# Attention and ternary feed-forward kernel: engine queue orders, weight plan, and the hand-over from attention to the output projection

### What is the reference?

```python
def attn(x, Wq, Wk, Wv, Wg, Wo):                 # x: 4 x 4096 x 1024, 8 heads of 128
    q = l2norm((x @ Wq).reshape(B, T, 8, 128));  k = l2norm((x @ Wk).reshape(B, T, 8, 128))
    v = (x @ Wv).reshape(B, T, 8, 128);          alpha = sigmoid(x @ Wg).reshape(B, T, 8, 128)
    # per step t: S = alpha_t[..., None] * S + k_t (outer) v_t ;  o_t = S^T q_t
    return o.reshape(B, T, 1024) @ Wo

def bitlinear(x, w, b):
    xq = act_quant(rmsnorm(x))       # 8 bit integers times a scale, per token
    wq = weight_quant(w)             # scale = 1 / mean|w|; clip(round(w * scale), -1, 1) / scale
    return einsum('bsd,fd->bsf', xq, wq) + b

x = layernorm(x + attn(x, Wq, Wk, Wv, Wg, Wo))
x = layernorm(x + bitlinear(gelu(bitlinear(x, w1, b1)), w2, b2))   # 1024 -> 4096 -> 1024
```

### What does the change do?

The loop's queues on TensorE, ScalarE and VectorE get new orders. TensorE turns the keys and projects the next keys before the last turn's outputs and this turn's scores. ScalarE does the norms, the query square and the copy of the turned keys (`key_turned`) first in a turn, and the gate's exponential and logarithm become two separate steps. VectorE scans one turn ahead and not two, and puts clips and means between the state additions. The weight plan takes four means a turn in the first turns and starts the ternary passes two turns earlier, and the last turn has no ternary piece. The output weights are loaded in two parts, from turns 35 and 36 on; input tiles 0 and 1 and output tiles 0 and 1 are loaded in turns 38 and 39. The output projection of tile 0 runs ahead of the last turn's outputs, in PSUM banks 0 and 1; those of tiles 1 and 2 run before the first FFN1. The bias is loaded in four parts on GpSimd's queue.

```diff
...
@@ -150,7 +151,7 @@
-        OTL = [xT[:, k * 1024:(k + 1) * 1024] for k in (8, 9)]
+        OTL = [wts[:, 2048:3072], wts[:, 5120:6144]]
@@ -164,18 +165,19 @@
-        MV, F1, F2 = 12, 7, 26
+        MV, F1, F2 = 12, 5, 23
         def mean_count(u):
-            return 0 if u < 0 or u >= F2 else 3 if u < F1 + 2 else 2 - u % 2
+            return 0 if u < 0 or u >= F2 else 4 if u < F1 + 2 else 2 - u % 2
         def tern_count(u):
-            return 0 if u < F1 + 2 else 1 + u % 2 if u < F2 else 3
+            return 0 if u < F1 + 2 or u == NU - 1 else 1 + u % 2 if u < F2 else 2 + u % 2
         MEANS = {u: MV + sum(mean_count(i) for i in range(-2, u)) for u in range(-3, NU)}
         TERNS = {u: sum(tern_count(i) for i in range(-2, u)) for u in range(-3, NU)}
-        ORDER_M = list(range(12)) + list(range(16, 32)) + list(range(12, 16)) + list(range(40, 64)) + list(range(32, 40))
+        ORDER_M = (list(range(12)) + [16, 17, 18, 19, 20, 21, 22, 12, 23, 24, 25, 13, 26, 27, 28, 14, 29, 30, 31, 15]
+                   + list(range(40, 60)) + [32, 60, 33, 34, 61, 35, 36, 62, 37, 38, 63, 39])
...
@@ -302,6 +304,8 @@
+                m = NQ - NSG + t // 4
+                sp.wait_ge(st_o[m % 2], 16 * (m // 2 + 1))
@@ -344,30 +348,31 @@
+                if u == NU - 2:
+                    sp.wait_ge(gate_mm, NU - UH)
+                    sp.wait_ge(key_mm, NU - UH)
+                    load_x(0)
+                    sp.wait_ge(qry_mm, NQ - NSG)
+                    load_o(0)
                 if u >= 1 and has_q(u - 1):
                     store_o(u - 1)
-                if u and TERNS[u - 1] < 16 <= TERNS[u]:
-                    sp.wait_ge(t_rd, 16)
-                    for i in range(32, 40):
-                        load_hold(i)
+                if u == NU - 1:
+                    sp.wait_ge(gate_mm, NU)
+                    sp.wait_ge(key_mm, NU)
+                    load_x(1)
+                    sp.wait_ge(qry_mm, NQ)
+                    load_o(1)
+                for b in range(8, 16):
+                    if u and TERNS[u - 1] <= b < TERNS[u]:
+                        sp.wait_ge(t_rd, b + 1)
+                        load_hold(24 + b)
                 for _ in range(sum(i not in HELD for i in mean_pieces(u)) + len(tern_pieces(u))):
                     if k < len(ORDER_L):
                         load_piece(k)
                         k += 1
-            sp.wait_ge(t_ok, 64)
-            sp.dma_start(out=B1B, in_=db1[:]).then_inc(ld_b1, 16)
-            sp.dma_start(out=B2, in_=db2[:]).then_inc(ld_b2, 16)
-            sp.wait_ge(gate_mm, NU)
-            sp.wait_ge(key_mm, NU)
-            sp.wait_ge(qry_mm, NQ)
-            sp.wait_ge(st_o[0], 8 * NQ - 16)
-            sp.wait_ge(st_o[1], 8 * NQ - 16)
-            load_x(0)
-            load_x(1)
-            load_o(0)
-            load_o(1)
             store_o(NU - 1)
@@ -375,8 +380,8 @@
+            turn1(0)
             refill(3)
-            turn1(0)
@@ -479,16 +484,29 @@
-                if u == NU - 3:
-                    pool.wait_ge(gate_mm, NU - 2)
-                    pool.wait_ge(key_mm, NU - 2)
-                    pool.wait_ge(qry_mm, NQ - 2)
-                    pool.dma_start(out=xT[:, 0:8192].rearrange("p (h n) -> p h n", h=8),
-                                   in_=dwo.rearrange("(h p) n -> p h n", p=128)).then_inc(ld_wo, 16)
+                if u == NU - UH:
+                    pool.wait_ge(gate_mm, u + 2)
+                    pool.wait_ge(key_mm, u + 2)
+                    pool.wait_ge(qry_mm, qn(u + 1) + 1)
+                    pool.dma_start(out=xT[:, 0:6144].rearrange("p (h n) -> p h n", h=6),
+                                   in_=dwo[0:768, :].rearrange("(h p) n -> p h n", p=128)).then_inc(ld_wo, 16)
+                if u == NU - UH + 1:
+                    pool.wait_ge(gate_mm, u + 2)
+                    pool.wait_ge(key_mm, u + 2)
+                    pool.wait_ge(qry_mm, qn(u + 1) + 1)
+                    pool.dma_start(out=xT[:, 6144:8192].rearrange("p (h n) -> p h n", h=2),
+                                   in_=dwo[768:1024, :].rearrange("(h p) n -> p h n", p=128)).then_inc(ld_wo, 16)
+            last_use = [max(j for j in range(k, len(ORDER_L), 6)) for k in range(5)]
+            for k in range(4):
+                pool.wait_ge(t_ok, ORDER_L[last_use[k]][1] + 1)
+                pool.dma_start(out=B1B[:, k * 1024:(k + 1) * 1024], in_=db1[:, k * 1024:(k + 1) * 1024]
+                               ).then_inc(ld_b1[k], 16)
+            pool.wait_ge(t_ok, ORDER_L[last_use[4]][1] + 1)
+            pool.dma_start(out=B2, in_=db2[:]).then_inc(ld_b2, 16)
             pool.wait_ge(ld_b2, 16)
             for t in range(PT):
-                pool.wait_ge(a_ok, 3 * t + 3)
+                pool.wait_ge(a_q, t + 1)
@@ -609,6 +627,16 @@
+            def out_proj(t):
+                pe.wait_ge(ld_o[t % 2], 16 * (t // 2 + 1))
+                if t >= 2:
+                    pe.wait_ge(a_ev, 2 * t)
+                for half in range(2):
+                    for h8 in range(8):
+                        mm = pe.matmul(ps[(4 if t else 0) + half][:, 0:512], OTL[t % 2][:, h8 * 128:(h8 + 1) * 128],
+                                       WO[h8][:, half * 512:half * 512 + 512], start=(h8 == 0), stop=(h8 == 7))
+                mm.then_inc(a_mm)
@@ -622,19 +650,16 @@
+                turn_keys(u)
+                if u + 1 < NU:
+                    key(u + 1)
                 if u and has_q(u - 1):
                     outs(u - 1)
-                if u >= 0 and has_q(u):
+                if has_q(u):
                     scores(u)
-                if u >= 0:
-                    turn_keys(u)
-                if 0 <= u + 1 < NU:
-                    key(u + 1)
-                if u >= 0:
-                    key_value(u)
-                if 0 <= u + 1 < NU:
-                    if has_q(u + 1):
-                        query(u + 1)
+                key_value(u)
+                if u + 1 < NU and has_q(u + 1):
+                    query(u + 1)
...
@@ -676,32 +691,36 @@
-            outs(NU - 1)
-            pe.wait_ge(ld_wo, 16)
-            pe.wait_ge(sc_mask, NQ)
-            pe.wait_ge(st_add, H8 * NTA)
-            out_proj(0)
+            pe.wait_ge(ld_wo, 32)
             pe.wait_ge(gate_exp, NU)
             pe.wait_ge(key_sq, NU)
             pe.wait_ge(key_dec, NU)
-            pe.wait_ge(key_tt, NU)
+            out_proj(0)
+            outs(NU - 1)
+            pe.wait_ge(sc_mask, NQ)
+            pe.wait_ge(st_add, H8 * NTA)
+            out_proj(1)
+            out_proj(2)
+            pe.wait_ge(a_ev, 2)
             pe.wait_ge(nrm_cl, NU + 1)
             pe.wait_ge(qry_sq, NQ)
             pe.wait_ge(qry_dec, NQ)
+            pe.wait_ge(key_tt, NU)
             pe.wait_ge(o_ev, NQ)
-            pe.wait_ge(t_ok, 64)
-            out_proj(1)
+            pe.wait_ge(t_ok, 32)
             for t in range(-1, PT):
                 if t + 1 < PT:
                     for s in range(4):
                         ffn1(t + 1, s)
-                if t + 3 < PT:
+                if 3 <= t + 3 < PT:
                     out_proj(t + 3)
                 if t + 1 < PT:
                     for s in range(4, 8):
                         ffn1(t + 1, s)
                 if t >= 1:
                     pe.wait_ge(f_ev2, 2 * t)
+                if t == 0:
+                    pe.wait_ge(t_ok, 64)
...
@@ -722,6 +741,10 @@
+            def gate_log(u):
+                np_ = unit(u)[3] // 128
+                gl = GL.rearrange("p (n w) -> p n w", w=130)[:, 0:np_, 1:129]
...
@@ -817,25 +841,30 @@
-                if 0 <= u + 1 < NU:
+                sums = [i for i in mean_pieces(u) if i in MEAN_A]
+                if u:
+                    rnorm(u)
+                if has_q(u):
+                    query_square(u)
+                key_turned(u)
+                if u + 1 < NU:
                     decays(u + 1)
+                if u + 2 < NU:
+                    gate_e(u + 2)
+                if u + 1 < NU:
                     pair_decay(u + 1)
+                    key_square(u + 1)
+                for i in sums[0:1]:
+                    mean_a(i)
                 if u + 2 < NU:
                     gate_log(u + 2)
-                if u >= 0:
-                    key_turned(u)
-                if jobs:
-                    scale_w(jobs[0])
-                if 0 <= u + 1 < NU:
-                    key_square(u + 1)
-                for i in mean_pieces(u):
-                    if i in MEAN_A:
-                        mean_a(i)
+                for i in jobs[0:1]:
+                    scale_w(i)
+                for i in sums[1:]:
+                    mean_a(i)
                 for i in jobs[1:]:
                     scale_w(i)
-                rnorm(u + 1)
-                if 0 <= u + 1 < NU and has_q(u + 1):
-                    query_square(u + 1)
+            rnorm(NU)
@@ -1028,42 +1057,45 @@
-                    scan(1)
```

(71 more changed lines are left out.)

### What did one profiled run look like?

How to read it: one execution, slowest core, us unless ns; L and a number is a source line. 1 busy time by engine, 2 the same in 40 slices (tenths; PEclk the granted TensorE clock), 3 DMA queues, 4 the chain that set the end, 5 groups by cost and what they waited for, 6 DMA issues and landing times.

```text
span 951.4 us, 16612 instructions; the slowest of 8 cores (945.9 to 951.4 us)
## 1 busy us (share of the span) xinstructions
PE 826.9 (87%) x4692; PEld 393.1 (41%) x4692; DVE 699.5 (74%) x1327; ACT 497.3 (52%) x838; POOL 178.9 (19%) x228
## 2 busy tenths in 40 slices
PE   2999888888688878336799999999999999999995
PEld 0444544444344444212344444444444444444442
DVE  0026888788598777514889888898889888988882
ACT  0336868888478888312355353535353434444351
POOL 3001445444243443301000000000000000000000
PEclk9999999999899989767999999999999999999999
DMA  8999866566963766861324343344435342433132
GB/s 138 169 259 289 262 162 140 154 137 193 288 158 80 166 201 212 161 188 38 78 56 89 78 100 67 89 87 91 80 76 105 74 103 54 78 67 78 34 76 80
DMA packets 144168, 119.76 MB, mean 126 GB/s; under 512 B 121296, under 2 KB 121424, under 8 KB 143184
## 3 DMA queue, kind: packets, MB, share of 16 engines
q1 hardware_dynamic: 138576, 103.50, 42.1%
q0 software_dynamic: 5504, 15.21, 10.5%
HBM read 96.14 MB, written 12.58 MB: 114 GB/s over the span
## 4 chain that ended last, share of the span: by engine, by line
PE 67%; ACT 8%; issue 8%; DVE 8%; DMA 7%; DVEq 1%; ACTq 0%; POOL 0%; SPq 0%; POOLq 0%
PE pt L672 23%; PE ps L663 23%; PE ps L653 6%; PE ps L518 3%; PE ps L506 3%; PE pt L506 3%; DMA xT<-od 2%; DMA xT<-xdm 2%; PE ps L528 2%; PE ps L539 2%; DVE work L987 2%; ACT stg L804 1%; DVE tern L1022 1%; ACT work L768 1%; DMA tern<-w2t 1%
## 5 line engine op out<-in xcount | busy, mean ns | idle before, releaser
L663 PE MATMUL ps<-tern,xT 128*128 128x512 fp8e4 x1024 | 231.6, 385 | 18.2 <-DMA xT<-xT 11.5
L663 PEld LDWEIGHTS ps<-tern,xT 128*128 128x128 bf16 x1024 | 101.3, 99 | 144.1 <-issue 27.4
L492 POOL TENSOR_TENSOR work<-work,stg 128x1024 f32<-128x1024 f32 x16 | 38.0, 2374 | 452.9 <-DVE work L1113 452.9
L672 PE MATMUL pt<-tern,vt 128*128 128x512 fp8e4 x512 | 111.8, 379 | 0.0
L1131 DVE SCALAR_TENSOR_TENSOR vt<-ps,scp,stg 128x512 f32<-128x512 f32 x128 | 89.7, 740 | 19.2 <-PE ps L663 19.0
L857 ACT ACTIVATE vt<-vt 128x1024 f32<-128x1024 f32 x64 | 66.0, 1053 | 31.7 <-DVE vt L1131 31.5
L1137 DVE TENSOR_REDUCE sct<-vt 128x1 f32<-128x1024 f32 x64 | 77.4, 1211 | 1.2 <-ACT vt L857 1.2
L653 PE MATMUL ps<-xT 128*128 128x512 bf16 x256 | 59.6, 387 | 21.4 <-DMA xT<-od 19.8
L935 DVE TENSOR_TENSOR_SCAN work<-below,work 128x520 f32<-128x520 f32 (+1 forms) x40 | 45.3, 1131 | 44.3 <-ACT work L726 37.6
L843 ACT ACTIVATE wts<-work 128x1024 f32<-128x1024 f32 x16 | 16.9, 1057 | 114.1 <-DVE work L1078 114.1
L1003 DVE TENSOR_REDUCE wmp<-tern 128x1 f32<-128x1024 f32 x24 | 28.0, 1209 | 64.0 <-DMA tern<-w1t 54.6
(11 more groups left out here) (129 smaller groups left out, 1341.3 us busy)
## 6 DMA issues: line engine op xcount, KB each, us to landing
stg<-w2t SPq DMA_DIRECT2D x48, 512.0 KB, 5.3
stg<-w1t SPq DMA_DIRECT2D x32, 512.0 KB, 7.2
tern<-w1t SPq DMA_DIRECT2D x16, 512.0 KB, 16.2
wts<-xtm SPq DMA_DIRECT2D x16, 512.0 KB, 4.1
xT<-xdm POOLq DMA_DIRECT2D x4, 1024.0 KB, 33.6
od<-work SPq DMA_DIRECT2D x32, 128.0 KB, 4.7
tern<-w2t SPq DMA_DIRECT2D x8, 512.0 KB, 14.2
out<-work SPq DMA_DIRECT2D x8, 512.0 KB, 2.9
```

The source lines that it names most:

```text
L663: mm = pe.matmul(ps[s % 4][:, 0:512], N1T[t % 2][:, c * 128:(c + 1) * 128], tern[:, c * 4096 + s * 512:c * 4096 + (s + 1) * 512], start=(c ...
L672: mm = pe.matmul(ps_z[half], N2F[t % 2][bb][:, c2 % 8 * 128:(c2 % 8 + 1) * 128], tern[:, 32768 + c2 * 1024 + half * 512:32768 + c2 * 1024 ...
```

### What were the times without the change?

| What | Value |
|---|---|
| Median of three runs | 953.5 us |
| The profiled execution's own time | 952.97 us |
| Span of its slowest core (core 6) | 951.4 us (cores: 945.9 to 951.4) |
| TensorE (PE) busy | 826.9 us, 87% |
| VectorE (DVE) busy | 699.5 us, 74% |
| ScalarE (ACT) busy | 497.3 us, 52% |
| GpSimd (POOL) busy | 178.9 us, 19% |
| DMA moved | 119.76 MB, mean 126 GB/s |
| Chain that ended last | PE 67%, ACT 8%, issue 8%, DVE 8%, DMA 7% |

### What was predicted before the run?

The prediction took waits between queues to bound the loop, no engine being full, and the transposing output load to hold up the hand-over: 953.5 - 20 (loop) - 23 (hand-over) = about 910 us, range 890 to 934.

### Did it help?

New time over old: 0.9667, so faster.

The changed kernel takes 921.9 us (median of four runs, 920.0 to 924.5), against 953.9 us for the kernel before on the same chip: a ratio of 0.9667, 95% interval 0.9639 to 0.9695, some 32 us faster. The prediction's 910 us is 12 us too low. In some executions, of the kernel before too, the cores of one die ran at a lower granted clock and took longer; every ratio in this document is of the other executions alone, and the medians of the tables are of all of them.

A forecast was written before the change was run, and what follows sets the result against it.

The forecast's parts named there:

- the key-value products' wait on ScalarE's copy: Attention loop: TensorE's products wait 31.9 us over 33 turns for the copied turned keys; most of this was to go.
- a part would come back: Attention loop: part of the freed wait returns, as VectorE and ScalarE have only some 15% free; net 20 us less.
- the sum: Whole kernel: 953.5 us less 20 us in the loop and 23 us at the hand-over, about 910 us.
- the loop's 20 us: Attention loop: net gain claimed from moving the key copy forward and outputs and scores ahead of the products, 20 us.
- The hand-over: From the loop's end to FFN1: loading tile 0 early and projecting it before the last outputs saves 23 us net.
- the 20.17 us load: Hand-over: transposing load of the outputs, behind bias and input loads with nothing running; all 20.17 us were to go.
- the 5.38 us projection: Hand-over: tile 0's projection, moved ahead of the last outputs; its 5.38 us before FFN1 were to go.
- tile 2's projection leaves FFN1: Hand-over: tile 2's projection is moved out of FFN1, counted as 3 us.
- tile 1's load gives 5 us back: Hand-over: tile 1's load still follows the last turn's store, so some 5 us of the gain are lost.
- The 16 tiles stay as they are: Stretch of the 16 tiles, after the hand-over: claimed unchanged, with no term in the forecast time.

### Why was the prediction right in kind and 12 us too low?

The cause of the measured 32 us: the new loop gives about 15 us and the new hand-over about 17 us. With the new loop and the old hand-over the kernel took 938.9 us, against 953.6 us before and 921.9 us with both.

**The loop's gain comes from the room around the copy of the turned keys: the room is needed, but it is not the whole gain.** The forecast was that the key-value products' wait on ScalarE's copy (31.9 us over 33 turns) would mostly go, a part would come back, and the loop would be 20 us shorter. The wait is gone and the loop ends 16 us earlier. With the two moves that make the room undone, the wait was 36.2 us, the loop ended 24 us later than in the changed kernel, and the time was 945.4 us; a part of that was a wait of the outputs on GpSimd, which the new VectorE order makes longer.

**A wait of 9 us that the sum did not have went too.** In the kernel before VectorE stood once for 8.4 to 10.0 us, on every core, for weight blocks that were reloaded all at once; that turn took 16.0 us in place of 7 to 8. The change reloads them one by one and the wait is gone. No run took this back alone, so its share is an estimate from the trace: 8 to 9 of the loop's 16 us. That the loop's 20 us came out near 16 is in part luck: this unpriced gain and the unpriced cost of the weight plan, below, nearly cancel.

**A part comes back through a full VectorE: right that it comes back, wrong that VectorE alone is to blame.** The clips went from 731 to 1111 ns and the scans from 1142 to 1438 ns, some 37 us of busy time that the sum did not have. What lengthens the clips is GpSimd's work beside them; VectorE is busy 49 of 50 us from 150 to 200 us. But with the clips put where GpSimd rests they took 686 ns, VectorE had 29 us back, and the loop ended where it had, at 377 us: the products then waited 20.6 us for GpSimd's scaled values in place of 20.8 us for VectorE's state addition. GpSimd's scaling hangs in its turn on a clamp on VectorE, and the moved clips stand ahead of that clamp; that this kept the loop as long is read from the queues and one turn of the trace, and not tried. Behind the copy two other arrivals stand close to one another, and taking one away leaves the next. Another part came back elsewhere: the key turn, moved to the front, waits 13.9 us for VectorE's key decay. All waits of TensorE's matmuls in the loop together fell only from 57 to 46 us in the mean of the cores.

**The weight plan was not priced: the step is missing.** With the old plan and all else new the loop ended at 369.4 us and the kernel took 912.2 us. The plan asks for four means a turn in the first turns, in place of three; from 70 to 150 us 476 matmuls got through on the slowest core, against 589 with the old plan. By the tenth turn the change was 5 us behind the kernel before. The plan costs about 10 us of the time. That alone is near to the whole miss, and so is the mis-sized load below; the two were not put right together.

**The hand-over: the mechanism was right, one term was mis-sized on the core that counts.** The forecast was 23 us: the 20.17 us load and the 5.38 us projection go, tile 2's projection leaves FFN1 (3 us), and tile 1's load gives 5 us back. Counted over the mean of the cores it gave 24 us, 16 up to the first FFN1 and 8 behind it. On the slowest core it gave 17 us, 10.3 and 6.9. The term that failed is tile 1's load: on five cores it took 11 to 18 us and TensorE stood waiting, since it was issued within 0.4 us of 2.5 MB of bias that the change moved to GpSimd's queue; on the other three it was 0.7 to 1.6 us ahead and took 5.9 to 7.0 us. Tile 0, whose own load the change did move out of the way (3.4 to 5.1 us), suffered with it, as VectorE evicts tile 1 before it normalizes tile 0. With the bias held until that load had landed, it took 4.3 to 5.8 us on all cores, and the ratio to before fell from 0.9667 to 0.9554, about 11 us. The bias then slowed tile 2's load (8.5 to 11.5 us) in its stead. The forecast put tile 1's load behind the last turn's store; on the slowest core it was issued 8 us ahead of that one, right behind the store of the turn before, and its neighbour was the bias. The Trainium skill, page "DMA: Bandwidth & Descriptors", section "Queues, rings and completion order", states that each DMA engine takes turns between its queues packet by packet; these loads agree with it, as both queues' transfers are slowed when they overlap: on the slowest core tile 1's load took 16.5 us and the last bias load 14.0 us, on the fastest core 5.9 and 8.6 us.

**The slowest core, not a mean one, sets the time.** The forecast took one core's rows of before, where all cores lay within 5.5 us, as all cores' future. The mean span fell by 40 us, to 909.4 us; the slowest by 32. A gain that hangs on which of two transfers is issued 1 us ahead falls differently on each core, and the metric takes the unlucky one. It isn't a fixed core: the one with 919.3 us took 903.3 us in another execution.

**"The 16 tiles stay as they are": off by some 4 us, in favour of the change.** From the first FFN1 to the end is 7.9 us shorter, of which the projection of tile 2 accounts for 3.5 (16 matmuls in 3.45 us in the trace of before). With the new loop and the old hand-over the stretch was not shorter (513.6 us against 513.1), so the hand-over gave it; that VectorE no longer evicts and normalizes tile 2 between the first FFN1's evictions is the likely reason, read from the queue order and not tried.

What stays open: why the store of 128 KB ahead of tile 0's load takes 11 to 16 us at the end of the new loop, in every kernel that has it (the store that met the bias in the kernel before took 11 to 13 us); weight pieces and output weights are in flight beside it, but no run took them away.

### What carries over to other kernels?

A wait that is freed in a tightly coupled loop is worth only the distance to the next arrival at the same instruction: list all that the instruction waits for, by when each arrives, before pricing the first. Look for single long waits too: one of 9 us, once in the loop, costs as much as 0.2 us in each of 40 turns. When loads are moved ahead into a busy stretch, ask of each large one which small load on the chain it is issued beside; hold the large one until the small one has landed, and follow it to the next small load that it will meet. And on several cores, price the change on the core with the worst order of issue.

### What did the runs show of the hardware?

An operation of VectorE can take nearly twice its time because of what GpSimd does beside it. In the stretch from 150 to 350 us the clips (128x1024, one input in SBUF, 32 bit) had a median of 681 ns before and 1268 ns after; moved to where GpSimd waits their mean was 686 ns, and with one GpSimd operation of each turn cut to 8 of its 512 columns the mean over the loop fell from 1111 to 988 ns. The scans (two inputs in SBUF) went from 1142 to 1438 ns, and no run brought them back (1440 ns with the clips moved, 1425 ns with less work on GpSimd); the query decay (681 ns before and after) and the state additions (345 and 335 ns), which read one input from PSUM, were not slowed. GpSimd's scaling of the values rose too, from 1011 to 1380 ns in the mean. The Trainium skill, page "SBUF — State Buffer", section "Who interferes with whom", states that a VectorE operation in a 2-port mode, or one with two SBUF inputs beside a GpSimd operation that reads SBUF, contends with GpSimd for shared ports, and that in the 2-port case whichever issues first has them for its whole instruction while the other is blocked. The rows of the scans, the query decay and the state additions agree; those of the clips agree if a clip runs in a 2-port mode, which no row here shows.

A transposing load of 128x1024 in bf16 took 4.3 to 5.8 us when 2.5 MB of plain loads from another engine's queue were held until it landed. In the changed kernel and those with the old plan, the clips moved and less work on GpSimd it took 5.5 to 7.0 us when it was issued 0.7 to 3.6 us ahead of them, 7.5 to 16.5 us when it was 0.1 to 0.3 us ahead, and 10.8 to 18.8 us when it was issued with them or up to 0.4 us behind. The lead doesn't explain every case: with the room for the key copy undone, one core had a load of 21.3 us at a lead of 1.2 us.
